# Routing in pieces between the gatings, ScalarE fills, and q/k parts stored once, in an attention and expert layer on eight cores

## The chip, the cores and the metric

The kernel runs on the 8 cores of one Trainium2 chip. All cores run the same program on their own 1024 tokens and exchange nothing. The time is the device time of the slowest core, in microseconds (us).

## The reference

`x` is (32, 256, 128) float32: 32 sequences of 256 tokens, width 128.

```python
xn = layernorm(x)
x + attention(xn) + experts(xn)

# attention: 16 heads of 8, each token looks at the last 64 (window), the first 63 from last_k_init, last_v_init
scores = einsum('blhd,blwhd->blwh', q, k_win) * 8 ** -0.5
out = einsum('blwh,blwhd->blhd', softmax(scores, axis=2), v_win).reshape(b, l, d) @ Wo.T

# experts: 32 of width 64 and a shared one of width 128
scores = sigmoid(h @ gate_w.T); sc = scores + gate_bias
# group score: sum of the two best of 4 experts; the best 4 of 8 groups are kept,
# then the best 8 experts; their scores, normalised to 2.5, are the combine weights
routed = sum_e combine[:, e] * (silu(h @ w_gate[e].T) * (h @ w_up[e].T)) @ w_down[e].T
shared = (silu(h @ sh_gate.T) * (h @ sh_up.T)) @ sh_down.T
```

## The kernel before

A core holds its tokens as two blocks of 512 (two sequences each). float32 products are made of three matmuls of high and low parts. Two experts of width 64 make one pair of 128 rows. There are 17 pairs (the last is the shared expert) and two blocks, so 34 **units**, unit n being pair n//2 of block n%2. A unit is a gate product, an up product (three matmuls each), and later a down product.

- **TensorE** runs the units in a loop written out by hand: `gate(n)`, what stands beside it, `up(n)`, `down`. `gate(n)` takes the bank that the up product of unit n-2 filled, so it waits until that was read. Beside the units stand, by tables: values (`V_AT`), the turned combine weights (`ROWS_AT`, "c"), the score maxima (`MAX_FROM`: two of 16 steps in each of eight units), their turned rows ("m"), and one **burst** per block (`ATT_AT`, units 19 and 33) in which all attention scores are made (L746), exponentiated on ScalarE and weighed with V (L769), eight steps u, with down products and combine casts between.
- **The combine cast** (L692) spreads a unit's weights over 128 rows in the one bank pC; VectorE multiplies the hidden state by it (L1207, `hidden_weighted`), and the next cast waits for that. ScalarE then makes the high part (L972), GpSimd the low part (L516), TensorE the down product.
- **Hidden state.** For units 0 to 5 (`EARLY`) ScalarE copies the up product (L956) and GpSimd multiplies (L511); from unit 6 on VectorE multiplies out of the bank (L1197, `hidden_up`).
- **Routing** (L1113 to L1167) is one chain of small VectorE operations ahead of the loop, over all 1024 tokens; `link` makes each step wait for the one before.
- **Attention stacks.** q and k are split into three bfloat16 parts. QS and KS hold 6 x 8 = 48 rows of part combinations per head. The parts go to DRAM and come back turned, on SyncE's queue (SP): `store_query_parts`, `store_key_parts`, then `load_stacks`. In DRAM there are six copies (`NR`), a row is 512 columns of one head's one element; a load moves pieces of 256 columns (192 for the shifted keys). `load_key_init` adds the 64 columns of the initial keys. Every stack load waits for all stores of its block, and the first max step of a sequence for its loads (`s_stk`) and the initial keys.
- **Fills.** QS is filled with the mask rows by VectorE (L1048), V cleared by GpSimd (L544, L547), the selection matrix SEL made by ScalarE (L949) before the layer norm.
- **normalise** (L1224 to L1230) divides the attention output on VectorE in three pieces; the pieces lie in banks that gate and up of the next units take, so these wait for it (`s_on`). Piece 0 stands between two hidden_weighted of the burst.

## Time and profile before

| | |
|---|---|
| runs, us | 165.17, 163.83, 175.61 (median 165.17) |
| profiled execution | 166.07 us, its span 164.3 us (core 1) |
| spans of the cores | 159.1 to 164.3 us |
| busy on core 1 | TensorE 84%, VectorE 74%, ScalarE 58%, GpSimd 53% |
| DMA | 13.44 MB, of 17264 packets 14814 under 2 KB |

The time of an execution holds 1.8 us beside the span. The span runs from the first to the last instruction of the slowest core. A busy TensorE is one that has matmuls in flight; its clock has two levels, 1.2 and 2.4 GHz, which the page gives as a granted clock of 0.5 and 1.0. In rows, an idle time stands in brackets with what ended it.

### The profile page before, as it was taken

Reading aid. Unit: us, or ns where it says so; the run is one execution under the profiler, and the core shown is the slowest. Engines: PE = TensorE matmul, PEld = TensorE weight load, DVE = VectorE, ACT = ScalarE, POOL = GpSimd, SP = SyncE. Lnnn points to the kernel's source line nnn. Section 1 sums busy time; section 2 is a strip of 40 time slices with the busy share of each in tenths; the row PEclk is TensorE's granted clock in tenths of the full one; section 3 lists DMA queues with packets and bytes.
Section 4 is the critical chain, followed back from the end, with each engine's and each line's share of the span. In section 5 each row is a group of like instructions: output and inputs, shape, how many; then the busy total and the mean of one; then the engine's idle time right before and its main releaser. Section 6 shows DMA issues by size and latency. Waiting matters only on the chain.

```text
span 164.3 us, 3824 instructions; the slowest of 8 cores (159.1 to 164.3 us)
## 1 busy us (share of the span) xinstructions
PE 138.7 (84%) x1490; PEld 101.9 (62%) x1490; DVE 122.1 (74%) x260; ACT 95.8 (58%) x175; POOL 87.0 (53%) x84
## 2 busy tenths in 40 slices
PE   6585999970399999989399869999999999699981
PEld 6474868740277666756277656667677767477750
DVE  5899999999929977885433986985788344447993
ACT  8973498980075553545868735423352766887830
POOL 8696769980056449339456534163091355366630
PEclk9955799997559999999999987999999999999999
DMA  4910329589999932003002989930010000000003
GB/s 133 240 35 0 96 48 341 88 168 125 126 125 196 393 104 80 4 0 108 0 6 69 128 80 143 129 97 0 0 54 0 0 12 0 4 4 4 2 4 128
DMA packets 17264, 13.44 MB, mean 82 GB/s; under 512 B 6495, under 2 KB 14814, under 8 KB 17246
## 3 DMA queue, kind: packets, MB, share of 16 engines
q1 hardware_dynamic: 16238, 10.64, 36.7%
q10 hardware_dynamic: 1008, 2.56, 5.8%
q8 instruction: 12, 0.20, 0.5%
q14 instruction: 6, 0.05, 0.2%
HBM read 9.27 MB, written 3.77 MB: 79 GB/s over the span
## 4 chain that ended last, share of the span: by engine, by line
PE 50%; DVE 36%; issue 5%; DMA 5%; SPq 1%; POOL 1%; ACT 0%; DVEq 0%
PE pR L588 7%; PE pR L589 6%; PE pR L590 6%; PE pC L692 5%; PE pF L655 5%; PE pO L588 4%; DVE KS L1058 4%; PE pR L769 4%; DVE RD L1229 3%; PE pF L746 3%; PE pO L589 3%; PE pO L590 3%; DVE HID L1207 3%; DMA QS<-MT 2%; DMA X<-x 2%
## 5 line engine op out<-in xcount | busy, mean ns | idle before, releaser
L516 POOL TENSOR_TENSOR HL<-HID,HH 128x512 fp32r<-128x512 f32 x34 | 43.8, 1287 | 49.3 <-ACT HH L972 49.3
L964 ACT ACTIVATE SG<-pR 128x512 f32<-128x512 f32 x28 | 16.7, 598 | 40.0 <-PE pR L590 39.9
L588 PE MATMUL pR<-xh,gu_hi 128*128 128x512 f32 x68 | 32.7, 481 | 8.0 <-DVE HID L1197 7.6
L1197 DVE TENSOR_TENSOR HID<-pR,SG 128x512 f32<-128x512 f32 x28 | 19.2, 690 | 20.0 <-issue 13.1
L1207 DVE TENSOR_TENSOR HID<-HID,pC 128x512 f32<-128x512 f32 x32 | 21.8, 681 | 10.9 <-PE pC L692 10.9
L589 PE MATMUL pR<-xl,gu_hi 128*128 128x512 f32 x68 | 27.7, 407 | 0.0
L590 PE MATMUL pR<-xh,gu_lo 128*128 128x512 f32 x68 | 27.4, 403 | 0.0
L972 ACT ACTIVATE HH<-HID 128x512 fp32r<-128x512 f32 x34 | 21.5, 633 | 9.8 <-DVE HID L1207 4.3
L1173 DVE TENSOR_REDUCE NM<-pF 128x4 f32<-128x512 f32 x32 | 20.5, 684 | 2.6 <-PE pF L655 2.5
L588 PEld LDWEIGHTS pR<-xh,gu_hi 128*128 128x128 f32 x68 | 13.6, 200 | 11.0 <-issue 8.0
L980 ACT ACTIVATE PT<-pF 128x512 f32<-128x512 f32 x32 | 17.3, 594 | 3.0 <-PE pF L746 3.0
L588 PE MATMUL pO<-HH,d_hi 128*128 128x512 f32 x34 | 17.1, 504 | 0.0
L692 PE MATMUL pC<-CTP,SEL 96*128 96x512 bf16 x32 | 12.4, 389 | 5.4 <-DVE HID L1207 5.3
L590 PEld LDWEIGHTS pR<-xh,gu_lo 128*128 128x128 f32 x68 | 13.2, 194 | 3.3
L493 POOL TENSOR_TENSOR gu_lo<-w_raw,gu_hi 128x512 fp32r<-128x512 f32 (+1 forms) x9 | 11.3, 1251 | 6.8 <-ACT gu_hi L865 6.8
L589 PEld LDWEIGHTS pR<-xl,gu_hi 128*128 128x128 f32 x68 | 13.4, 198 | 2.3
L589 PE MATMUL pO<-HL,d_hi 128*128 128x512 f32 x34 | 13.7, 402 | 0.0
L590 PE MATMUL pO<-HH,d_lo 128*128 128x512 f32 x34 | 13.6, 401 | 0.0
L746 PEld LDWEIGHTS pF<-QS,KS 128*128 128x128 bf16 x256 | 9.0, 100 | 5.3 <-issue 5.0
L746 PE MATMUL pF<-QS,KS 128*128 128x64 bf16 x256 | 10.6, 196 | 1.3 <-DMA QS<-MT 1.3
L655 PEld LDWEIGHTS pF<-KS,QS 128*64 128x64 bf16 x256 | 7.8, 112 | 6.1 <-issue 6.1
L769 PE MATMUL pR<-PT,V 128*32 128x64 f32 x512 | 10.9, 228 | 0.0
(140 smaller groups left out, 236.4 us busy)
## 6 DMA issues: line engine op xcount, KB each, us to landing
w_raw<-w_experts ACTq DMA_DIRECT2D x6, 384.0 KB, 4.8
QS<-q_dram SPq DMA_DIRECT2D x4, 384.0 KB, 12.2
KS<-k_dram SPq DMA_DIRECT2D x4, 384.0 KB, 13.9
KS<-k_dram SPq DMA_DIRECT2D x4, 288.0 KB, 12.3
w_raw<-w_experts SPq DMA_DIRECT2D x2, 384.0 KB, 6.6
q_dram<-QP SPq DMA_DIRECT2D x2, 384.0 KB, 5.1
k_dram<-KP SPq DMA_DIRECT2D x2, 384.0 KB, 6.0
X<-x SPq DMA_DIRECT2D x2, 256.0 KB, 3.8
```

The costliest lines, as they stand in the source:

```text
L516: pool.tensor_tensor(HL[:, n % HH_SLOTS, :], HID[:, n % HID_SLOTS, :], HH[:, n % HH_SLOTS, :].bitcast(f32), ALU.subtract).then_inc(s_hl, 1)
L588: nc.tensor.matmul(dst, hi, m_hi, start=start, stop=False)
L589: nc.tensor.matmul(dst, hi, m_lo, start=False, stop=False)
L590: return nc.tensor.matmul(dst, lo, m_hi, start=False, stop=stop)
L692: nc.tensor.matmul(pC[:, :], SEL[:, j * P:(j + 1) * P], CTP[:, b * TB:(b + 1) * TB], start=True, stop=True).then_inc(s_cb, 1)
L746: last = nc.tensor.matmul(dst[:, i * WIN:(i + 1) * WIN], KS[:, w % 2, h, s, (w // 2) * P:(w // 2 + 1) * P], QS[:, h, q0:q0 + WIN], start=T ...
L769: last = nc.tensor.matmul(dst[32 * g:32 * g + 32, cols], V[:, u, v0:v0 + HG * DH], p, start=i % 2 == 0, stop=i % 2 == 1)
L972: nc.scalar.activation(HH[:, n % HH_SLOTS, :], HID[:, n % HID_SLOTS, :], copy).then_inc(s_hh, 1)
L980: nc.scalar.activation(PT[:, k % 4, :], front("s", b, k)[:, :], ACT.Exp).then_inc(used("s", b, k)[0], 1)
L1173: v.tensor_reduce(NM[:, t, hg * HG:(hg + 1) * HG], front("max", b, k)[:, :].rearrange("p (h r) -> p h r", h=HG), AX.X, ALU.max, negate=Tru ...
L1197: v.tensor_tensor(HID[:, n % HID_SLOTS, :], up_bank(n)[:, :], silu_at(n), ALU.mult).then_inc(s_h1, 1)
L1207: v.tensor_tensor(h, h, pC[:, :], ALU.mult).then_inc(s_hid, 1)
```

## The change

- **Routing** is cut into six pieces. Unit n (0 to 5) on VectorE: hidden_up(n), then piece n. `EARLY` goes: all units are gated by VectorE; GpSimd's and ScalarE's part in units 0 to 5 goes.
- **Fills:** QS by ScalarE in two operations of 128x4096 ahead of the layer norm; V cleared by ScalarE after silu(0) and silu(1); SEL, now by one operation of 96x2048 after three small ones, after silu(2). The key fills 0 and 1 stand ahead of both front_low.
- **Stacks:** each part is stored once, as soon as it is made (six stores of 128 KB for a block instead of six with 1536 KB). The columns of Wq and Wk are ordered so that element comes before head; `GROUPS` loads 24, 16 and 8 rows from neighbouring parts. Block 0 loads both sequences in one go where rows allow: 12 loads, then 6 for the initial keys, all awaited before its first max step. Block 1: per sequence 10 transfers instead of 4. The parts of block 1 are stored ahead of the residual loads.
- **Tables:** bursts at units 17 and 33, maxima from 7 and 18, the other tables two or three earlier. In a burst the first cast stands ahead of the scores, the second behind `up`, the others at u+2 instead of u+1; VectorE does one hidden_weighted ahead of hidden_up, and all three pieces of normalise behind the last hidden_weighted.

```diff
-    PAIRS = [(0, 3), (3, 5), (5, 6)]
+    NPART = 3
+    GROUPS = ((0, 0, 0, 3), (3, 0, 1, 2), (5, 0, 2, 1))
-    EARLY = 6
-    ATT_AT = {19: 0, 33: 1}
+    ATT_AT = {17: 0, 33: 1}
-    FIRST_WEIGHTED = 9
-    PACE = ((1, 1), (1, 1, 0), (2,))
+    FIRST_WEIGHTED = 7
+    PACE = ((1, 1), (1, 0), (2,))
-    V_AT = {6: (0, 0), 7: (0, 1), 28: (1, 0), 29: (1, 1)}
-    ROWS_AT = {8: [("c", 0)], 17: [("m", 0)], 29: [("m", 1)]}
-    MAX_FROM = {9: 0, 20: 1}
+    V_AT = {3: (0, 0), 4: (0, 1), 26: (1, 0), 27: (1, 1)}
+    ROWS_AT = {6: [("c", 0)], 15: [("m", 0)], 27: [("m", 1)]}
+    MAX_FROM = {7: 0, 18: 1}
...
+            def store_parts(b):
+
+                for a in range(NPART):
+                    sp.wait_ge((s_p1, s_p2, s_p3)[a], 2 * b + 1)
+                    sp.dma_start(q_dram[b][a], QP[:, a, :]).then_inc(s_pst[b], 16)
+                    sp.wait_ge((s_p1, s_p2, s_p3)[a], 2 * b + 2)
+                    sp.dma_start(k_dram[b][NPART - 1 - a], KP[:, NPART - 1 - a, :]).then_inc(s_pst[b], 16)
+
+            def stacked(t, a0, n):
+
+                return t[a0:a0 + n].rearrange("a (d h) t -> (a d) h t", d=DH)
...
+                for r0, aq, ak, n in GROUPS:
+                    sp.dma_start(QS[rows(r0, n), :, own], stacked(q_dram[b], aq, n)[:, :, own],
+                                 max_dma_last_dim=2048).then_inc(sem, 16)
+                for r0, aq, ak, n in GROUPS:
+                    keys = stacked(k_dram[b], ak, n)
+                    for s in range(s0, s1):
+                        sp.dma_start(KS[rows(r0, n), 0, :, s, WIN:L],
+                                     keys[:, :, s * L:(s + 1) * L - WIN]).then_inc(sem, 16)
+                    sp.dma_start(KS[rows(r0, n), 1, :, s0:s1, :].rearrange("p h s r -> p h (s r)"),
+                                 keys[:, :, own], max_dma_last_dim=2048).then_inc(sem, 16)
...
-            pool.memset(V[:, 0:6, :], 0.0).then_inc(s_vz, 1)
             weights_low(0)
             weights_low(1)
-            pool.memset(V[:, 6:, :], 0.0).then_inc(s_vz, 1)
             front_part3(0, 0)
             front_part3(0, 1)
-            for n in range(EARLY):
-                early_hidden(n)
...
+            def fill_queries(h0, h1):
+
+                act.wait_ge(s_ident, 2)
+                nc.scalar.activation(QS[:, h0:h1, :].rearrange("p h (c q) -> p (h c) q", q=WIN),
+                                     ident[:, MASK_ROW:P].rearrange("p (a q) -> p a q", a=1)
+                                     .broadcast_to([P, (h1 - h0) * NT * 2, WIN]), copy).then_inc(s_qfill, 1)
...
             for n in range(UNITS):
                 silu(n)
-                if n < EARLY:
-                    up_copy(n)
+                if n < 2:
+                    clear_values(n * NU // 2, (n + 1) * NU // 2)
+                elif n == 2:
+                    selection()
...
-                if n >= EARLY:
-                    hidden_up(n)
-                for i, w in enumerate(weighted_at[n]):
+                first_weighted = 1 if n in ATT_AT else 0
+                for w in weighted_at[n][:first_weighted]:
                     hidden_weighted(w)
-                    if n in ATT_AT and i == BURST_WEIGHTED - 3:
-                        normalise(ATT_AT[n], 0)
+                hidden_up(n)
+                for w in weighted_at[n][first_weighted:]:
+                    hidden_weighted(w)
+                if n < len(routing):
+                    routing[n]()
...
-                    for piece in range(1, NP):
+                    for piece in range(NP):
                         normalise(ATT_AT[n], piece)
```

VectorE at the end of the routing, before the change (SB_ to MRP are routing, HID<-pR,SG is a gating, NM a score maximum, QKF the rest of q or k):

```order
L1160 SCALAR_TENSOR_TENSOR MR<-MS,den 128x256
L1164 CAST MRP<-MR 128x8x32
L1165 TENSOR_TENSOR MS<-MR,MRP 128x256
L1166 CAST MRP<-MS 128x8x32
L1167 TENSOR_TENSOR MRP<-MS,MRP 128x8x32
L1197 TENSOR_TENSOR HID<-pR,SG 128x512 x2
L1104 SCALAR_TENSOR_TENSOR QKF<-pO,QP 128x512
L1104 SCALAR_TENSOR_TENSOR QKF<-pO,KP 128x512
L1197 TENSOR_TENSOR HID<-pR,SG 128x512
L1173 TENSOR_REDUCE NM<-pF 128x4 x2
```

The same place with the change (L1191 is the gating, L1201 hidden_weighted):

```order
L1155 SCALAR_TENSOR_TENSOR MR<-MS,den 128x256
L1191 TENSOR_TENSOR HID<-pR,SG 128x512
L1161 CAST MRP<-MR 128x8x32
L1162 TENSOR_TENSOR MS<-MR,MRP 128x256
L1163 CAST MRP<-MS 128x8x32
L1164 TENSOR_TENSOR MRP<-MS,MRP 128x8x32
L1191 TENSOR_TENSOR HID<-pR,SG 128x512
L1170 TENSOR_REDUCE NM<-pF 128x4 x2
L1191 TENSOR_TENSOR HID<-pR,SG 128x512
L1201 TENSOR_TENSOR HID<-HID,pC 128x512
L1095 SCALAR_TENSOR_TENSOR QKF<-pO,QP 128x512
L1095 SCALAR_TENSOR_TENSOR QKF<-pO,KP 128x512
```

The first gating before is that of unit 6 and stands behind the whole routing. Now there is one gating after each piece, and the second parts of q and k of block 1 come after the first maxima.

TensorE at the start of the first burst, before the change (L746 scores, L692 casts, L588 to L590 an up product on pR and a down product on pO, L769 weighing):

```order
L746 MATMUL pF<-QS,KS 128x64 x16
L692 MATMUL pC<-CTP,SEL 128x512
L588 MATMUL pR<-xh,gu_hi 128x512
L589 MATMUL pR<-xl,gu_hi 128x512
L590 MATMUL pR<-xh,gu_lo 128x512
L692 MATMUL pC<-CTP,SEL 128x512
L588 MATMUL pO<-HH,d_hi 128x512
L589 MATMUL pO<-HL,d_hi 128x512
L590 MATMUL pO<-HH,d_lo 128x512
L746 MATMUL pF<-QS,KS 128x64 x16
```

With the change:

```order
L676 MATMUL pC<-CTP,SEL 128x512
L730 MATMUL pF<-QS,KS 128x64 x16
L572 MATMUL pR<-xh,gu_hi 128x512
L573 MATMUL pR<-xl,gu_hi 128x512
L574 MATMUL pR<-xh,gu_lo 128x512
L676 MATMUL pC<-CTP,SEL 128x512 x2
L572 MATMUL pO<-HH,d_hi 128x512
L573 MATMUL pO<-HL,d_hi 128x512
L574 MATMUL pO<-HH,d_lo 128x512
L730 MATMUL pF<-QS,KS 128x64 x16
```

The casts run one step further ahead: three stand before the second pair of scores where two stood.

## Rows read from the trace of the kernel before

**Rows 1.** Span and granted TensorE clock of each core.

```profile
core 0: 159.1 us, clock 0.957
core 1: 164.3 us, clock 0.927
...
core 3: 159.2 us, clock 0.946
```

**Rows 2.** TensorE in order of time, core 1: start us, us, engine, line, operation.

```profile
43.67 0.77 PE L588 MATMUL pR<-xh,gu_hi 128*128 128x512 f32 x1 [7.64 <-DVE HID L1197]
...
48.74 0.84 PE L655 MATMUL pF<-KS,QS 128*64 128x128 bf16 x16
...
95.96 0.39 PE L692 MATMUL pC<-CTP,SEL 96*128 96x512 bf16 x1 [1.94 <-DVE HID L1207]
...
101.88 0.64 PE L655 MATMUL pF<-KS,QS 128*64 128x128 bf16 x16
```

**Rows 3.** VectorE in order of time, core 1.

```profile
24.58 1.39 DVE L1113 TENSOR_TENSOR SB_<-SC,bias 128x256 f32<-128x256 f32 x1
...
32.34 1.21 DVE L1123 TENSOR_TENSOR g<-g 128x64 f32<-128x64 f32 x1
33.58 0.23 DVE L1124 TENSOR_TENSOR GS<-g 128x64 f32<-128x64 f32 x1
...
42.84 1.28 DVE L1197 TENSOR_TENSOR HID<-pR,SG 128x512 f32<-128x512 f32 x2
...
94.75 0.56 DVE L1230 TENSOR_TENSOR O<-O,RD 128x256 f32<-128x256 f32 x1
```

**Rows 4.** GpSimd in order of time, core 1, then core 0.

```profile
25.64 7.82 POOL L511 TENSOR_TENSOR HID<-HID 128x512 f32<-128x512 f32 x6
...
10.02 2.82 POOL L544 MEMSET V<- 128x3264 f32 x1
...
22.49 1.21 POOL L505 TENSOR_TENSOR KP<-QKF,KP 128x512 bf16<-128x512 f32 x1
```

**Rows 5.** TensorE in order of time: core 0 twice, then core 3.

```profile
15.76 0.50 PE L588 MATMUL pR<-xh,gu_hi 128*128 128x512 f32 x1 [2.89 <-POOL d_lo L493]
...
42.80 0.64 PE L655 MATMUL pF<-KS,QS 128*64 128x128 bf16 x16 [1.83 <-DMA KS<-k_dram]
...
43.93 0.64 PE L655 MATMUL pF<-KS,QS 128*64 128x128 bf16 x16 [1.00 <-DMA KS<-k_dram]
```

**Rows 6.** ScalarE in order of time, core 0.

```profile
2.15 5.75 ACT L949 ACTIVATE SEL<-ident 32x2048 bf16<-32x2048 f32 x3
...
20.30 0.38 ACT L905 ACTIVATE SC<-pC 128x256 f32<-128x256 f32 x1 [3.05 <-PE pC L626]
...
21.74 1.28 ACT L964 ACT_TABLE_LOAD   x1
```

**Rows 7.** SyncE's queue in order of time, core 0, then core 1.

```profile
23.93 2.21 SPq L406 DMA_DIRECT2D k_dram<-KP  x3
...
28.92 0.30 SPq L425 DMA_DIRECT2D QS<-q_dram  x1
...
87.96 0.34 SPq L425 DMA_DIRECT2D QS<-q_dram  x1
```

**Rows 8.** DMA issues: size, median us from issue to landing.

```profile
q_dram<-QP SPq DMA_DIRECT2D x2, 128.0 KB, 5.7
...
KS<-ki_dram SPq DMA_DIRECT2D x2, 96.0 KB, 4.0
QS<-MT SPq DMA_DIRECT2D x6, 16.0 KB, 3.0
```

**Rows 9.** Stretches of core 1: length, busy TensorE, its weight loads, VectorE, ScalarE, GpSimd, granted clock, DMA share, GB/s.

```profile
40.00:42.00 2.00, 0.00 (x0) 0.00 (x0) 1.80 (x6) 0.00 (x0) 0.00 (x0) 0.50 1.25 116
...
46.00:48.00 2.00, 2.00 (x7) 1.61 (x6) 0.38 (x1) 1.86 (x3) 1.49 (x2) 0.50 1.34 120
...
88.50:97.50 9.00, 7.06 (x170) 5.41 (x170) 7.22 (x14) 5.33 (x11) 3.92 (x4) 0.97 1.06 123
98.00:100.00 2.00, 2.00 (x35) 1.48 (x29) 1.62 (x5) 0.75 (x2) 1.13 (x1) 0.50 0.44 97
...
162.00:163.00 1.00, 0.00 (x0) 0.00 (x0) 0.00 (x0) 0.00 (x0) 0.00 (x0) 1.00 0.95 356
```

More of the change, by code:

```diff
@@ L144, in dram @@
             return nc.dram_tensor(name, shape, dt, kind="Internal").ap()
-        q_dram = [dram(f"q{b}_dram", [P, NR, TB], bf16) for b in range(NBLK)]
-        k_dram = [dram(f"k{b}_dram", [P, NR, TB], bf16) for b in range(NBLK)]
-        ki_dram = dram("ki_dram", [P, NR, WIN], bf16)
+        q_dram = [dram(f"q{b}_dram", [NPART, P, TB], bf16) for b in range(NBLK)]
+        k_dram = [dram(f"k{b}_dram", [NPART, P, TB], bf16) for b in range(NBLK)]
+        ki_dram = dram("ki_dram", [NPART, P, WIN], bf16)
         ident = sb("ident", [P, P])
@@ L435, in load_key_init @@
-            def load_key_init():
-                sp.wait_ge(s_kid, 16 * len(PAIRS))
-                for s in range(SEQ):
-                    sp.dma_start(KS[0:M_ROW, 0, :, s, 0:WIN], stacked(ki_dram)).then_inc(s_kis, 16)
+            def store_parts(b):
[4 more added lines that the diff above has]
+                    sp.dma_start(k_dram[b][NPART - 1 - a], KP[:, NPART - 1 - a, :]).then_inc(s_pst[b], 16)
@@ new lines, in stacked, with rows, load_stacks @@
+            def stacked(t, a0, n):
+                return t[a0:a0 + n].rearrange("a (d h) t -> (a d) h t", d=DH)
+            def rows(r0, n):
+                return slice(r0 * DH, (r0 + n) * DH)
+            def load_stacks(b, s0, s1):
+                own = slice(s0 * L, s1 * L)
+                sem = s_stk[b][s0]
+                for r0, aq, ak, n in GROUPS:
[8 more added lines that the diff above has]
+                                 keys[:, :, own], max_dma_last_dim=2048).then_inc(sem, 16)
@@ L441, in max_rows, with load_key_init @@
+            def load_key_init():
+                sp.wait_ge(s_kid, 16)
+                for s in range(SEQ):
+                    for r0, aq, ak, n in GROUPS:
+                        sp.dma_start(KS[rows(r0, n), 0, :, s, 0:WIN], stacked(ki_dram, ak, n)).then_inc(s_kis, 16)
             def max_rows(b):
@@ L476, in _ @@
                 sp.dma_start(XR[:, b, :], x_t[b]).then_inc(s_xr, 16)
-            store_query_parts(1)
-            store_key_parts(1)
             max_rows(0)
-            load_stacks(1)
+            sp.wait_ge(s_pst[1], 16 * NPST)
+            for s in range(SEQ):
+                sp.wait_ge(*ready("s", 0, 2 * NQ * (s + 1) - 1))
+                own = slice(s * L, (s + 1) * L)
+                sp.dma_start(QS[M_ROW:M_ROW + 3, :, own], QS[M_ROW + 3:M_ROW + 6, :, own]).then_inc(s_stk[1][s], 16)
+                load_stacks(1, s, s + 1)
             max_rows(1)
@@ L646, in max_scores @@
                 s, c = divmod(t, L // P)
-                if k % (NT * NG // SEQ) == 0:
+                if k == 0 or b > 0 and k % (NT * NG // SEQ) == 0:
                     pe.wait_ge(s_stk[b][s], 16 * NSTK[b])
-                    pe.wait_ge(s_kis, 16 * SEQ)
+                    pe.wait_ge(s_kis, 16 * SEQ * len(GROUPS))
                 for i in range(HG):
@@ L810, in _ @@
                 casts = list(weighted_at[n])
+                if downs and n not in ATT_AT:
+                    down(downs.pop(0))
+                for w in casts[:1]:
+                    combine_broadcast(w)
                 if n in ATT_AT:
@@ L813, in _ @@
                     scores(ATT_AT[n], 1)
-                elif downs:
-                    down(downs.pop(0))
-                for w in casts[:1]:
-                    combine_broadcast(w)
                 up(n)
+                if n in ATT_AT:
+                    for w in casts[1:2]:
+                        combine_broadcast(w)
                 if n == 0:
@@ L829, in _ @@
                     for u in range(NU):
-                        for w in casts[u + 1:u + 2]:
+                        for w in casts[u + 2:u + 3]:
                             combine_broadcast(w)
@@ L899, in front_part2 @@
                 act.wait_ge(*read("qk"[i], b))
-                nc.scalar.activation((QP, KP)[i][:, 1, :], QKF[:, i, :], copy).then_inc(s_p2, 1)
+                nc.scalar.activation(part(i, 1), QKF[:, i, :], copy).then_inc(s_p2, 1)
             def front_router():
@@ L1147, in route_experts @@
                 link(last)
+            def route_experts():
                 for t in range(NTA):
@@ L1265, in _ @@
             route_scores()
-            route_groups()
-            route_group_mask()
-            route_experts()
-            route_weights()
+            routing = (route_groups, route_top_groups, route_group_mask, route_experts, route_weights, route_parts)
             for n in range(UNITS):
```

129 lines of the change are left out of this document (48 added, 81 removed).

## The prediction

> **What bounds the kernel now.** I read the spans of the cores first. They spread from 159.1 to 164.3 us [rows 1], and the slowest sets the time, so the question is where core 1 loses 5.2 us against core 0. In TensorE's order of time the one long gap of core 1 ends at 43.67, when gate(8) starts after 7.64 us of idling, released by VectorE's gating [rows 2]. VectorE's own order shows why: routing starts at 24.58, and the first gating (unit 6) only at 42.84 [rows 3]. GpSimd's six multiplications of 25.64 to 33.46 [rows 4] lie over the first half; in that half a 128x64 operation takes 1.21 us, and one of the same size 0.23 us as soon as they are over [rows 3]. So routing is a chain that other work stretches.
>
> At that end TensorE starts at a granted clock of 0.50 [rows 9]. On cores 0 and 3 the next bound shows: the first max step waits for the key stacks until 42.80 and 43.93 [rows 5]. From that step to the end of the span it takes 116.3 and 115.3 us there, and 115.6 on core 1, which starts it at 48.74 [rows 1, 2, 5]. So the rest of the kernel is nearly rigid, and **the start of the first max step decides the time**.
>
> **Part 1, VectorE's chain.** Unslowed, the routing from GS at 33.58 to 42.84 is 9.3 us [rows 3]. The seven operations ahead of it took 9.0 us; GpSimd's multiplications go, so I cost them at 2.0 us (seven at 0.23 would be 1.6, seven at 1.21 are 8.5; the near end, as only the third parts of q and k are left on GpSimd beside them). Six gatings of half of 1.28 us are 3.8. Sum 15.1 us. It starts once silu(0) is there. On core 0 the sigmoid SC starts at 20.30, and gate(0), ahead of its product, started at 15.76 released by GpSimd's low part [rows 5, 6]. The V clear of 2.82 us [rows 4] ahead of that low part goes; against it ScalarE's fill is longer: three operations of 2048 columns took 5.75 us, so 8192 columns take about 7 us, 1 us later for the layer norm behind it. Net 1.2 us earlier: SC at 19.1, second parts to 20.1, table load 1.28 [rows 6], silu 0.5: 22.0. So routing ends at about 37, and combine rows, up(6) and gate(7) (0.6, 0.7, 0.7) bring TensorE to the first max step at 39. It stands at unit 7 now, two units earlier in the program. ScalarE has two clears of 2176 columns (2 us each by SEL's rate) and SEL (2.8 with the three small ones) in units 0 to 2, each about as long as VectorE's piece of the unit; 0.4 us of that shows. If GpSimd's operations hit the pieces after all, VectorE is late by 1 us for each hit.
>
> **Part 2, the stacks.** Third parts end on GpSimd at 23.7 on core 0 [rows 4]; there the stores end at 26.1 and the loads start at 28.92 [rows 7]. With SC 1.2 us earlier they end at about 22.4. One store of 128 KB is left behind them; it landed in 5.7 us in a queue of 1536 KB, and 16 KB took 3.0 us [rows 8]; I take 2.5. Loads start at **25**. They bring the same bytes: queries and odd keys 1.57 MB, now in 2 KB packets instead of 512 B, shifted keys 0.59 MB in 384 B, initial keys 0.20 MB. Small packets move 116 to 123 GB/s [rows 9]: 4.8 us for the shifted keys; initial keys under the 4.0 us of their landing [rows 8], say 2.5. The 1.57 MB take 12.9 us at that rate (if packets give nothing) and 4.4 us at the 356 GB/s of the output store [rows 9], whose packets are as large but go to 128 rows instead of 48. No row has large packets for 48 rows; I take the middle, 8.5, as the packet fits the one end and the rows the other. Sum 15.8, with bounds 11.7 and 20.2; landing 0.7. The first max step starts at **41.5** (37.5 to 46), 2.5 us behind TensorE's arrival: the stacks are what is late next.
>
> On the other hand the Trainium skill, SBUF — State Buffer, section "Door 1: The DMA port swizzle", says that a transfer is as fast as the SBUF ports that its partitions reach, 8 partitions to a port. By it rows 0 to 47 reach half of the ports, four of which serve 8 rows, and an estimate from its 435 GB/s for 16 ports gives 14.5 us instead of 15.8, so 1.3 us less in the sum.
>
> **Part 3, from there to the end.** 115.7 us (mean of the three cores) as before. Two more units lie between: six matmuls each, 1.4 us, so +2.8 (casts, maxima and downs only change places). The second parts of block 1 (1.2 us on VectorE) lay in the gap and now stand in the loop, where VectorE has no slack in the max units: +1.2. Clock: TensorE idles before the max step as on core 0, but has idled in parts of units 0 to 7 too: +0.6, by bounds 0 and the 2.9 us that 5.8 us at half clock cost on core 1.
>
> First burst: the idle of 1.94 us before 95.96, where the cast waited for a hidden_weighted queued behind piece 0 of normalise [rows 2, 3], goes, and with it a stretch at clock 0.50 [rows 9] that costs 1.7: -3.6. What is late next: all three pieces run in a row behind the last hidden_weighted, 9.7 us by the trace, and gate and up of the next two units need their banks; TensorE has 5.0 us of work before gate(18), 1.3 before up(18), about 1.5 before gate(19), so it waits some 2.6 us. Net **-1.0** (bounds -3.6 and +1.5). Second burst: piece 0 starts one step earlier and the tail is VectorE's chain: -0.6.
>
> Block 1's stacks: triggered at 87.96 [rows 7], moved in the 9 us to 97.5 [rows 9], needed at 101.88 [rows 2]: 4.4 us of cover. Ten issues instead of four take 3 us more but mostly overlap the moving, and the need comes 1 to 2 us sooner. I cost it at nothing; without the cover it would be 1 to 2 us. Part stores of block 1 pass ahead of the residual loads on SyncE; both land long before they are needed.
>
> **Sum.** 41.5 + 115.7 + 2.8 + 1.2 + 0.6 - 1.0 - 0.6 = 160.2 us of span on every core. With the 1.8 us beside the span that is 162.0, against the profiled 166.07. That execution stands 0.9 above the median 165.17, so I take off half of it: **161.5 us**. What the median of this kernel can tell from no change is about 2%, so 161.9 to 168.5 counts as no difference.
>
> **Rivals.**
>
> *The transfers hide* (chance 0.20). Large packets go at the high rate; TensorE's own arrival at 39 decides, 2.5 us less, and the burst gives 2 us more: 157.5 us. For it: the output store's 356 GB/s. Against: it does not write 48 rows.
>
> *Uneven engines* (0.22). A load of 24, 16 and 8 rows is not dealt to all 16 DMA engines alike: 24 rows to 12 engines, 8 rows to 8, so the busiest carries 2 + 1 + 1 = 4 rows where 48 rows put 3 on each. Then 15.8 becomes 21, the max step starts at 46.7, and the time is 166.7: no difference. Against: DMA share is high with 48 rows already [rows 9] and no row has such shapes. By the Trainium skill, DMA: Bandwidth & Descriptors, section "Why a DMA increments its semaphore by 16 and not by 1", the number of engines is the largest up to 16 that divides the outer sizes, which gives just this dealing; no trace here shows single engines.
>
> *Narrow loads cost by the piece* (0.08), the other side. 18 loads and each with a cost of its own: three narrow ones of 16 KB land 3.0 us after issue [rows 8] though they hold next to nothing. At 1.4 us a load in a row, 25 us plus landing put the max step at 51, and block 1's ten per sequence make TensorE wait 2 us after the burst: 173 us. It decides from a max step later than 48.5. Against: issues of about 0.5 us overlapped before.
>
> *The stall only moves* (0.05). VectorE is busy without a gap from 20 to 45 in both, GpSimd and ScalarE still touch it, and gatings that it did not do before delay gate(2) to gate(7) as much as gate(8) gains: 165 us.
>
> My forecast has 0.45, with its own range 159.5 to 163.5. Faster by over 2%: 0.28 of the forecast's 0.45 and the 0.20, so 0.48. Within 2%: 0.17, 0.22 and 0.05, so 0.44. Slower: 0.08. The range reaches from the quick transfers to the uneven engines, 157.5 to 167.5; outside lie the narrow loads and the edges.
>
> **What would show it.** The six multiplications and the idle before gate(8) gone; routing pieces of 1.5 to 2.5 us, ending near 37 on all cores, with spans within 2 us of each other; stack loads issued from 25 on; the first max step near 41.5, released by a DMA; GB/s above 150 while they run; from there 119 us to the end; the idle in the burst at the second cast kept, the one at the last gone, and short waits for normalise behind it. I am wrong if the max step waits beyond 45, if TensorE's clock stays at 0.5 through units 0 to 10, or if the cores still spread by 5 us.

## The result: 13% slower

The changed kernel takes **186.15 us** (median of 4 runs, 186.02 to 189.08), the kernel before 164.57 beside it. The ratio is 1.133, with a 95% interval of 1.124 to 1.141. The forecast was 161.5 with a range of 157.5 to 167.5, so it missed by 24.6 us and had the sign wrong. Medians here and below are of all executions; the ratios leave out those in which a group of cores ran slower than in the others.

The spans of the cores, from the view that [rows 1] show for the kernel before; all of them are longer now:

```profile
core 0: 182.6 us, clock 0.916
core 1: 184.4 us, clock 0.875
...
core 3: 180.3 us, clock 0.915
```

### The front came as forecast

Core 1 in order of time (start us, us, engine, line, operation, idle before and what ended it): ScalarE twice, VectorE twice, TensorE once.

```profile
2.15 7.11 ACT L934 ACTIVATE QS<-ident 128x4096 bf16<-128x4096 f32 x2
18.25 0.38 ACT L892 ACTIVATE SC<-pC 128x256 f32<-128x256 f32 x1 [1.80 <-PE pC L610]
...
21.67 0.69 DVE L1191 TENSOR_TENSOR HID<-pR,SG 128x512 f32<-128x512 f32 x1 [0.93 <-DVE SB_ L1104]
...
36.43 0.43 DVE L1164 TENSOR_TENSOR MRP<-MS,MRP 128x256 bf16<-128x256 f32 x1
...
37.00 1.06 PE L661 MATMUL pF<-identb,MRP 128*96 128x128 bf16 x8 [3.81 <-DVE MRP L1164]
```

The first gating stands at 21.67, where before it came at 42.84 [rows 3]. Routing ends at 36.9 (forecast 37), the fills take 7.1 us (7), the sigmoid starts at 18.25 (19.1). The idle of 7.64 us ahead of gate(8) [rows 2] is gone; what is left of it are the 3.81 us ahead of the turned combine weights (L661). TensorE is through gate(7) at 40.7, where 39 was forecast.

### The stacks did not

SyncE's queue on core 1, block 0's loads and then the first and the last but one of block 1's; it answers to [rows 7]:

```profile
23.50 1.29 SPq L414 DMA_DIRECT2D QS<-q_dram  x3
24.84 1.73 SPq L419 DMA_DIRECT2D KS<-k_dram  x2
...
38.84 14.39 SPq L429 DMA_DIRECT2D KS<-ki_dram  x6
...
99.07 2.20 SPq L414 DMA_DIRECT2D QS<-q_dram  x3
...
117.03 2.52 SPq L419 DMA_DIRECT2D KS<-k_dram  x1
```

And what TensorE waits for, the first max step of either block, where [rows 2] have 48.74 and 101.88 with no wait:

```profile
57.07 1.06 PE L639 MATMUL pF<-KS,QS 128*64 128x128 bf16 x16 [16.34 <-DMA KS<-ki_dram]
...
115.10 1.06 PE L639 MATMUL pF<-KS,QS 128*64 128x128 bf16 x16 [6.50 <-DMA KS<-k_dram]
```

The loads start at 23.50, earlier than the forecast's 25, and the max step comes **33.6 us** later, not 16.5. Core 1 is the far end there: over the eight cores this stretch is 30.3 to 33.6 us, with a median of 31.8. Block 1's stacks, costed at nothing, hold TensorE for 6.2 to 8.2 us on the eight cores. Both waits stand on every core (14.2 to 16.3 us for block 0), so this is no matter of one slow core.

Stretches of core 1 (columns as in [rows 9]; the last three are granted clock, DMA share, GB/s):

```profile
30.00:34.00 4.00, 2.96 (x11) 1.46 (x9) 3.83 (x23) 3.83 (x13) 0.86 (x1) 1.00 1.01 111
...
50.00:54.00 4.00, 0.00 (x0) 0.00 (x0) 0.00 (x0) 0.00 (x0) 0.00 (x0) 0.50 0.63 61
...
58.00:62.00 4.00, 4.00 (x26) 2.80 (x23) 2.97 (x6) 0.62 (x2) 0.00 (x0) 0.50 0.00 0
...
114.00:118.00 4.00, 2.90 (x21) 2.38 (x22) 1.39 (x3) 0.00 (x0) 0.00 (x0) 0.50 0.91 121
```

Three things to see. At 50 to 54 us nothing computes and the DMA engines are still only 0.63 busy at 61 GB/s: the transfer is the bound, but not with all its engines. While they are all busy (30 to 34), everything together moves no more than 111 GB/s; the forecast had put the large packets at 185. And TensorE runs at its lower level (0.50, 1.2 GHz) behind both waits.

### Where the time went, by stage

Medians over the eight cores of each profiled execution, in us, from TensorE's order of time: the start of block 0's first max step, from there to block 1's first max step, and from there to the end of the span. The fourth column is the second without the wait for block 1's stacks, so it tells how long TensorE takes until it arrives.

| kernel | front | to block 1's max | to the end | arrival |
|---|---|---|---|---|
| before | 44.9 | 52.8 | 62.4 | 52.8 |
| changed | 54.8 | 58.8 | 69.0 | 51.4 |
| e1: changed, stacks of before | 40.3 | 52.4 | 68.6 | 50.5 |
| e8: as e1, and burst of before | 40.3 | 53.8 | 67.1 | 53.8 |
| e2: 48-row loads | 48.0 | 55.1 | 68.5 | 51.4 |
| e3: 16-row loads | 50.0 | 56.2 | 68.4 | 51.4 |
| e4: 8-row loads | 64.6 | 64.6 | 70.7 | 51.4 |
| e5: 48 rows, split waits | 40.9 | 54.0 | 68.2 | 50.9 |
| e6: as e5, burst of before | 40.7 | 53.8 | 67.2 | 53.5 |
| e7: as e2, initial keys first | 49.0 | 55.1 | 68.2 | 51.4 |
| e9: block 0 cut, block 1 whole | 58.0 | 54.6 | 68.2 | 51.4 |
| e11: as e8, routing wait filled | 39.9 | 51.8 | 67.2 | 51.8 |

Between the changed kernel and e1 lie 21.3 us: 14.5 in the front, 6.4 up to block 1's max step, 0.4 behind it.

### The profile page after: what moved, and what is told of

It is laid out like the page before. It is cut to its first block, busy times and chain, and to the rows that moved or that the text cites. A ratio compares the mean times of both kernels' runs of the same rounds, so it can differ in the third digit from the quotient of the medians.

```text
span 184.4 us, 3844 instructions; the slowest of 8 cores (180.3 to 184.4 us)
## 1 busy us (share of the span) xinstructions
PE 142.1 (77%) x1490; PEld 103.3 (56%) x1490; DVE 115.5 (63%) x264; ACT 99.3 (54%) x174; POOL 72.5 (39%) x76
## 4 chain that ended last, share of the span: by engine, by line
PE 43%; SPq 18%; DVE 16%; DMA 9%; ACT 6%; issue 5%; POOL 1%; DVEq 0%
SPq L429 7%; PE pR L572 6%; PE pR L574 6%; PE pR L573 6%; DMA KS<-k_dram 5%; SPq L421 5%; SPq L419 4%; PE pF L639 4%; PE pC L676 4%; ACT QS L934 4%; PE pO L572 3%; DVE HID L1201 3%; DMA KS<-ki_dram 3%; PE pO L573 2%; PE pO L574 2%
## 5 line engine op out<-in xcount | busy, mean ns | idle before, releaser
L959 ACT ACTIVATE SG<-pR 128x512 f32<-128x512 f32 x34 | 20.3, 597 | 58.1 <-PE pR L574 58.1
L1191 DVE TENSOR_TENSOR HID<-pR,SG 128x512 f32<-128x512 f32 x34 | 23.4, 691 | 22.4 <-PE pR L574 12.6
L572 PE MATMUL pR<-xh,gu_hi 128*128 128x512 f32 x68 | 34.0, 501 | 2.1 <-ACT SG L959 1.2
L1201 DVE TENSOR_TENSOR HID<-HID,pC 128x512 f32<-128x512 f32 x32 | 21.8, 682 | 12.1 <-PE pC L676 12.1
L639 PE MATMUL pF<-KS,QS 128*64 128x128 bf16 x256 | 11.6, 240 | 22.8 <-DMA KS<-ki_dram 16.3
L573 PE MATMUL pR<-xl,gu_hi 128*128 128x512 f32 x68 | 28.4, 417 | 0.0
L574 PE MATMUL pR<-xh,gu_lo 128*128 128x512 f32 x68 | 28.3, 416 | 0.0
L639 PEld LDWEIGHTS pF<-KS,QS 128*64 128x64 bf16 x256 | 8.8, 121 | 29.6 <-issue 29.6
L676 PE MATMUL pC<-CTP,SEL 96*128 96x512 bf16 x32 | 13.1, 410 | 4.3 <-DVE HID L1201 4.3
L574 PEld LDWEIGHTS pR<-xh,gu_lo 128*128 128x128 f32 x68 | 13.7, 201 | 3.4
L573 PEld LDWEIGHTS pR<-xl,gu_hi 128*128 128x128 f32 x68 | 13.9, 204 | 2.2
```

Of the source, the lines that this page charges most:

```text
L572: nc.tensor.matmul(dst, hi, m_hi, start=start, stop=False)
L573: nc.tensor.matmul(dst, hi, m_lo, start=False, stop=False)
L574: return nc.tensor.matmul(dst, lo, m_hi, start=False, stop=stop)
L639: last = nc.tensor.matmul(dst[half * WIN:(half + 1) * WIN, i * P:(i + 1) * P], QS[:, h, q0:q0 + WIN], KS[:, half, h, s, c * P:(c + 1) * P] ...
L676: nc.tensor.matmul(pC[:, :], SEL[:, j * P:(j + 1) * P], CTP[:, b * TB:(b + 1) * TB], start=True, stop=True).then_inc(s_cb, 1)
L959: nc.scalar.activation(silu_at(n), gate_bank(n)[:, :], ACT.Silu).then_inc(s_sg, 1)
```

## The experiments

Theory A: a load is dealt by its number of rows, and 24 or 8 rows don't reach all 16 DMA engines. B: each load has a price. C: the larger packets or the new layout are slow in themselves.

### e1: the change with the stacks of before

Six copies are stored, and three loads bring each sequence of block 0 (with block 1's copy of mask rows, four), as in the kernel before.

```diff
-    GROUPS = ((0, 0, 0, 3), (3, 0, 1, 2), (5, 0, 2, 1))
+    PAIRS = [(0, 3), (3, 5), (5, 6)]
...
-            load_stacks(0, 0, SEQ)
-            load_key_init()
+            load_key_init()
+            for s in range(SEQ):
+                load_stacks(0, s, s + 1)
```

> The change with the part stores and stack loads of the kernel before (six copies in DRAM, 48 rows in a load, 8 loads, initial keys ahead of them); routing in pieces, fills, tables and bursts as changed. If the loads alone made the change slower, the first max step (57.1 us after the change, 48.7 on core 1 before) comes at 42 to 45 us, the 6.5 us wait behind the first burst goes, and the time is 160 to 164 us. If something else in the change costs (ScalarE's fills, the new order of the bursts), it stays above 170 us.

Measured: 165.59 us, ratio 1.002 (0.997 to 1.006); the max step comes at 40.3, sooner than expected, and the time is 1.6 us above the expected 160 to 164. Core 2, the slowest, whose load of q starts later than the changed kernel's:

```profile
27.95 0.30 SPq L423 DMA_DIRECT2D QS<-q_dram  x1
...
41.13 0.64 PE L642 MATMUL pF<-KS,QS 128*64 128x128 bf16 x16 [0.72 <-DMA KS<-k_dram]
```

That is 13.2 us from this load to the max step (16.9 from the initial keys, which go ahead at 24.2), since only the initial keys and sequence 0 are awaited there; on the other seven cores the step waits for no load at all. So **the stacks are the whole loss**, and the rest of the change, together, is worth nothing that can be measured.

### e2, e3, e4: the way the 48 rows are cut

All keep the change's layout, packets and awaiting of both sequences. e2 stores six copies and e3 four, so that one load holds 48 or 16 rows.

```diff
 e2  GROUPS = ((0, 0, 0, 6),)
 e3  GROUPS = ((0, 0, 0, 2), (2, 2, 2, 2), (4, 0, 1, 2))
 e4  GROUPS = ((0, 0, 0, 1), (1, 1, 1, 1), (2, 2, 2, 1), (3, 0, 1, 1), (4, 1, 2, 1), (5, 0, 2, 1))
```

> The change with six copies of the parts in DRAM in its new order (element before head), each copy stored by its own 128 KB store, so that one load brings 48 rows: 4 loads and 2 for the initial keys instead of 12 and 6. Packets are as after the change. From the first stack load to the first max step the change took 33.6 us. Theory A, rows dealt unevenly to the DMA engines (4 rows on the busiest, here 3): 25 us. Theory B, each narrow load has its own cost: 15 us or less. Theory C, the new order in DRAM or the large packets are slow to read: stays at 33 us. The stores are twice as many, so the loads start about 1.5 us later.

> The change with four copies in DRAM instead of three (part 0 twice), so that the 48 rows come in three groups of 16 rows instead of 24, 16 and 8. As many loads (12 and 6), the same packets and bytes. Theory A (even dealing, 3 rows on each engine): first load to first max step 25 us instead of 33.6. Theory B (cost by the load): 33 us as before. Theory C (order in DRAM): 33 us.

> The change with six groups of 8 rows: 24 loads and 12 for the initial keys, the same packets and bytes. Theory A (8 engines carry everything, 6 rows each instead of 4): first load to first max step 50 us instead of 33.6. Theory B (cost by the load, twice as many): 60 us or more. Theory C: 33 us.

Measured: 175.23 us (ratio 1.060, 1.053 to 1.068), 178.01 (1.077, 1.070 to 1.085) and 206.08 (one run). First load and first max step on the slowest core of each, e2, e3, e4:

```profile
25.74 0.33 SPq L418 DMA_DIRECT2D QS<-q_dram  x1
48.01 1.06 PE L645 MATMUL pF<-KS,QS 128*64 128x128 bf16 x16 [6.78 <-DMA KS<-ki_dram]
```

```profile
23.19 1.28 SPq L419 DMA_DIRECT2D QS<-q_dram  x3
50.35 1.06 PE L646 MATMUL pF<-KS,QS 128*64 128x128 bf16 x16 [9.96 <-DMA KS<-ki_dram]
```

```profile
24.04 2.66 SPq L414 DMA_DIRECT2D QS<-q_dram  x6
65.01 1.06 PE L639 MATMUL pF<-KS,QS 128*64 128x128 bf16 x16 [23.72 <-DMA KS<-ki_dram]
```

From the first load to the max step that is 22.3 us (6 loads), 27.2 (18), 33.6 for the change (18) and 41.0 (36). One stretch each of e2 (in the time of its large packets) and of e4:

```profile
34.00:38.00 4.00, 0.28 (x3) 0.31 (x4) 3.40 (x7) 0.57 (x2) 1.99 (x2) 0.93 1.34 126
```

```profile
50.00:54.00 4.00, 0.00 (x0) 0.00 (x0) 0.00 (x0) 0.00 (x0) 0.00 (x0) 0.50 0.59 68
```

The share falls to about half with 8-row loads, which speaks for A, though 41.0 is less than the 50 that A gave for e4 (B gave 60). C falls, as the same layout and packets cost 22.3 us when cut into whole loads. e3 and the change have as many loads and, but for one more stored copy, differ in the dealing alone: 6.4 us, or 5.1 in the medians over the cores (26.7 and 31.8). But e2 alone is 5.8 us over the forecast's 16.5: while its large packets move, the engines carry 126 GB/s, as they did with before's small ones (116 to 123 [rows 9]). And e3 against e2 shows 4.9 us that A doesn't explain (4.5 in the medians). Some 2.4 us of that are an earlier start, at 23.2 against 25.6, as e3 stores fewer copies; its max step comes 2.0 us later.

Other bytes pass in the same stretch: core 6 of e2 moves 3.29 MB from 26 to 48 us, of which the stacks are 2.36. The rest is a load of weights (0.39 MB) and the first part stores of block 1, which stand ahead of the residual loads now. No run takes them away, so what they cost is not known.

### m1 and m2: transfers by themselves

Ten lone transfers each, behind the output of the split version (e5), one awaited before the next begins.

> Edit: the split version with ten lone transfers behind the output, each waited for before the next; its time is not compared, only the ten stretches are read. (1) 48 rows of 16 KB from the q store, 2 KB packets, 0.79 MB; (2) the same shape from the expert weights; (3) 128 rows of 6 KB, 2 KB packets; (4) 48 rows, 17 x 512 bytes; (5) 128 rows, 12 x 512 bytes; (6) two loads of 32 rows x 12 KB to rows 0 to 63; (7) the same to rows 0 to 31 and 64 to 95; (8) 24, (9) 16, (10) 8 rows of 16 KB. If the number of receiving rows sets the rate, (1) and (2) run at 110 to 140 GB/s and (4) no slower, and (3) and (5) at over twice that. If the packet size sets it, (1) to (3) run at 200 GB/s or more and (4), (5) near 120. If the source's layout did it, (1) is slower than (2). If port spread matters, (7) is faster than (6). If a load is dealt by its number of rows, (8) shows a DMA share of at most 0.75 of the 16 engines, (9) up to 1.0, (10) at most 0.5, and (10) takes as long as (9) with half the bytes; if dealing doesn't matter, (8) to (10) take 3 : 2 : 1 times one another.

Stretches of m1 on core 0, from the first to the last quarter of a microsecond in which bytes move (columns as above): transfers (1), (3), (4), (5), (6), (8), (9) and (10).

```profile
162.25:168.75 6.50, 0.00 (x0) 0.00 (x0) 0.00 (x0) 0.00 (x0) 0.00 (x0) 0.53 0.76 121
178.50:181.75 3.25, 0.00 (x0) 0.00 (x0) 0.00 (x0) 0.00 (x0) 0.00 (x0) 0.50 0.75 242
183.25:186.75 3.50, 0.00 (x0) 0.00 (x0) 0.00 (x0) 0.00 (x0) 0.00 (x0) 0.50 0.74 119
188.75:192.25 3.50, 0.00 (x0) 0.00 (x0) 0.00 (x0) 0.00 (x0) 0.00 (x0) 0.50 0.80 225
193.50:197.75 4.25, 0.00 (x0) 0.00 (x0) 0.00 (x0) 0.00 (x0) 0.00 (x0) 0.50 0.88 187
205.25:208.25 3.00, 0.00 (x0) 0.00 (x0) 0.00 (x0) 0.00 (x0) 0.00 (x0) 0.50 0.54 131
210.00:212.00 2.00, 0.00 (x0) 0.00 (x0) 0.00 (x0) 0.00 (x0) 0.00 (x0) 0.50 0.63 131
214.00:215.75 1.75, 0.00 (x0) 0.00 (x0) 0.00 (x0) 0.00 (x0) 0.00 (x0) 0.50 0.30 75
```

The same 0.79 MB take 6.5 us to 48 rows, 4.25 to 64 and 3.25 to 128: **to fewer and longer rows the same bytes take longer**. These transfers do not tell the number of rows from the bytes in each. Taken from the weights, (2), it is 6.25 us, so the layout in memory is not it; in 512-byte packets, (4) and (5), it is 3.5 us for 0.42 MB to 48 rows and 3.5 for 0.79 MB to 128, so the packet isn't either. A load of 8 rows takes nearly the time of one of 16 with half the bytes, at half the share.

> Edit: the split version with ten stretches of lone loads behind the output, each awaited before the next; its time is not compared. 0.79 MB to 48 rows in 2 KB packets: (1) one load of 48 rows, (2) three of 16, (3) 24 + 16 + 8 as in the change, (4) six of 8, (5) eight loads of all 48 rows and 2 KB a row. 0.42 MB in 512-byte packets: (6) one of 48, (7) three of 16, (8) 24 + 16 + 8, (9) six of 8. (10) 24 + 16 + 8 to rows 0 to 47 and again to rows 64 to 111. The lone 48-row load took about 6.2 us before. If dealing by rows is the cost, (1) and (2) take the same, (3) 4/3 of it and (4) twice it, with a DMA share of 0.5; (5) takes what (1) does. If each load has a price of its own, (2) is 0.8 us longer than (1) and (5) 2 to 3 us longer. If dealing matters only with small packets, (3) and (4) are as (1), and (8), (9) show 4/3 and twice of (6).

Stretches of m2 on core 0: one load of 48 rows, three of 16, the change's 24 + 16 + 8, six of 8, and eight loads of all 48 rows with 2 KB a row.

```profile
166.50:173.00 6.50, 0.00 (x0) 0.00 (x0) 0.00 (x0) 0.00 (x0) 0.00 (x0) 0.52 0.85 121
175.00:181.00 6.00, 0.00 (x0) 0.00 (x0) 0.00 (x0) 0.00 (x0) 0.00 (x0) 0.50 0.97 131
183.00:191.25 8.25, 0.00 (x0) 0.00 (x0) 0.00 (x0) 0.00 (x0) 0.00 (x0) 0.50 0.72 96
193.50:205.50 12.00, 0.00 (x0) 0.00 (x0) 0.00 (x0) 0.00 (x0) 0.00 (x0) 0.50 0.50 66
208.00:212.50 4.50, 0.00 (x0) 0.00 (x0) 0.00 (x0) 0.00 (x0) 0.00 (x0) 0.50 0.84 175
```

On cores 0, 3 and 6 the change's cut takes 8.25 to 8.75 us against 6.25 to 6.5 for the whole load and 6.0 to 6.75 for three of 16 (4/3 of 6.5 is 8.7), and six loads of 8 take 11.75 to 12.25. The 512-byte packets give the same picture: 3.25 to 3.5 us, 3.0 to 3.5, 4.25 to 5.25, 6.25 to 6.5. The change's cut to rows 0 to 47 and again to 64 to 111 takes 15.5 to 17.25 us, twice the one. **For lone transfers theory A is settled**, in size too: about 4/3 and nearly twice. B has no price here: three loads are as quick as one, and eight loads of short rows are quicker, which no theory had foreseen. The Trainium skill, DMA: Bandwidth & Descriptors, section "Why a DMA increments its semaphore by 16 and not by 1", deals a load to the largest number of engines up to 16 that divides its outer size; the measured shares of 0.72 for 24 + 16 + 8 and 0.50 for 8 rows agree.

### e5 and e7: split waits, and the order of the queue

```diff
 e5 against e2
-            load_stacks(0, 0, SEQ)
             load_key_init()
+            for s in range(SEQ):
+                load_stacks(0, s, s + 1)
-                if k == 0 or b > 0 and k % (NT * NG // SEQ) == 0:
+                if k % (NT * NG // SEQ) == 0:
```

e7 only puts `load_key_init()` ahead.

> Edit: as the 48-row version, but the initial keys are loaded first, then sequence 0, then sequence 1, each in one load of q and one of k, and each half of the first maxima waits for its own loads only (512-byte packets again). If the wait for everything at once was a cost of its own, the loads start near 25.7, initial keys (0.3 MB) and sequence 0 (1.57 MB, half of what stands behind the first 1.9) are there some 13 to 14 us later, so the first max step starts near 39.5 to 41 in place of 48.0, the second half does not wait over 1 us, and the time falls from 175.2 to 163 to 167 (span lower by 7 to 9 us, and at 0.5 clock less). If only the sum of bytes counts (the same queue has to empty before TensorE can run on), the second half waits for what the first saved and the time stays at 172 to 176.

> Edit: the 48-row version with the initial keys ahead of the stacks and everything else as there: the first max step still waits for all of block 0's loads. It separates the order of the queue from the split of the waits. If the split is what gains, the max step stands where the 48-row version has it, 47 to 49 us, and the time is within 1.5 us of 175.2. If the initial keys at the end of the queue were the cost (many small rows behind large ones), it starts 2 us or more earlier.

Measured: e5 169.15 us (ratio 1.027, 1.017 to 1.037), e7 176.64 (2 runs). Core 0 of e5:

```profile
41.30 1.07 PE L646 MATMUL pF<-KS,QS 128*64 128x128 bf16 x16 [0.91 <-DMA KS<-k_dram]
```

e5's max step starts at 40.9 in the median, e7's at 49.0. So awaiting both sequences at once costs 7 us of front on top of everything else, and the order of the queue nothing. (e5's packets are of 512 bytes again, which made no difference in m1.) The 14.5 us of front between the changed kernel and e1 are thus 6.8 up to e2, 7.1 from there to e5, and 0.6. e5's time fell by 6 us to 169.15, which is above the expected 163 to 167: each block-1 wait stayed at 2.9 to 4.2 us, and on core 1 block 0's at 3.91.

### e6 and e8: the order of the burst

```diff
+                    scores(ATT_AT[n], 0)
+                    scores(ATT_AT[n], 1)
...
                 for w in casts[:1]:
                     combine_broadcast(w)
-                    scores(ATT_AT[n], 0)
-                    scores(ATT_AT[n], 1)
...
-                        for w in casts[u + 2:u + 3]:
+                        for w in casts[u + 1:u + 2]:
...
+                    if n in ATT_AT and i == BURST_WEIGHTED - 3:
+                        normalise(ATT_AT[n], 0)
...
-                    for piece in range(NP):
+                    for piece in range(1, NP):
```

e6 is this on e5, e8 on e1.

> Edit: the split version with the burst's order as before the change (down projections and casts, and the softmax's normalising put where it stood), the tables as changed. The prediction credited the new order with 1.0 us (bounds -1.5 to +3.6). Trace of the changed kernel: the burst from scores to gate(18) took 18.2 us against 21.9 before, of which part is the clock. If the order is what saved it, this version is 1 to 3.6 us slower than the split version; if the smaller stretch came from the tables or the clock, within 0.7 us of it.

> Edit: the change with the stores and loads of before and with the burst's order of before; what is left of the change is the routing in pieces, the two moves to ScalarE and the tables. The split version lost 2.9 us by the new burst order (169.15 against 166.27), although the burst itself became 1 to 2 us shorter: there the stacks of block 1 then came 3.5 us too late and the clock stayed at 0.5 for some microseconds behind the waits. With before's stacks the wait for block 1 was 1.6 to 1.8 us with the new order. If waits and clock are what the new order loses by, this kernel shows none over 0.5 us and no clock below 1.0 there, and is 0.5 to 2 us faster than 165.6, that is 163.5 to 165. If the order is slower in itself, it is 2.5 us or more faster; if the forecast's gain of 1.0 for the order was right, it is 1 us slower, 166.5.

Measured: e6 166.27 us, ratio 1.009 (1.002 to 1.017), so 2.9 us faster than e5 and not slower. Core 0's first max step of block 1, e5 and then e6:

```profile
96.19 0.64 PE L646 MATMUL pF<-KS,QS 128*64 128x128 bf16 x16 [3.48 <-DMA KS<-k_dram]
```

```profile
94.19 0.64 PE L646 MATMUL pF<-KS,QS 128*64 128x128 bf16 x16 [0.47 <-DMA KS<-k_dram]
```

The table shows what the order does. With the new one TensorE arrives at block 1's max step 2.6 us sooner (50.9 against 53.5), there waits 2.9 to 4.2 us for stacks that are no earlier, and then needs 1.0 us more to the end. So the gain is turned into a wait.

e8 took 164.22 us beside a kernel before of 164.78 (medians; its ratio of 1.012, 1.003 to 1.021, rests on the two lowest of 17 runs of before, 161.38 and 162.72). Against e1, arrival is 3.3 us later and there is no wait on any core; to the max step that leaves 1.4 us more, and 1.5 us less behind it. By the times e8 is 1.4 us quicker than e1's 165.59, taken in another measurement, and so within what was expected. Core 0's first max step of block 1 in e1, then core 1 at 91 to 96 us, e1 and e8:

```profile
92.35 0.64 PE L642 MATMUL pF<-KS,QS 128*64 128x128 bf16 x16 [1.84 <-DMA KS<-k_dram]
```

```profile
91.00:96.00 5.00, 2.98 (x22) 2.24 (x22) 4.67 (x13) 2.24 (x5) 2.78 (x3) 0.71 1.13 149
```

```profile
91.00:96.00 5.00, 5.00 (x107) 3.71 (x104) 4.64 (x16) 4.55 (x9) 2.80 (x3) 1.00 0.64 107
```

In e1 TensorE stands idle there (2.98 of 5 us busy) and its clock falls; in e8 it works through at 1.00. The median cores are done at nearly the same time, at 161.5 and 161.2. **The new order is worth 3.3 us on TensorE and nothing at the end**, with before's stacks, and it costs some 2 us with the new ones in whole loads (e5's median core ends at 163.6, e6's at 161.5; 2.9 us by the times).

### e9: block 0 cut, block 1 whole

```diff
-    GROUPS = ((0, 0, 0, 6),)
+    GROUPS = (((0, 0, 0, 3), (3, 3, 3, 2), (5, 5, 5, 1)), ((0, 0, 0, 6),))
```

> Edit: block 0's stacks loaded in groups of 24, 16 and 8 rows as in the change, block 1's in one group of 48 rows (six stored copies as in the 48-row version). It splits the cost of the groups over the blocks. If block 1's late stacks cost their wait and the clock behind it on top of block 0's, the time is 178.5 to 181.5, nearer the change's 186.15 than the 48-row version's 175.23 by no more than block 0's longer wait (some 6 to 9 us of first max step) allows. If block 1's wait only takes up slack that is lost anyway, it is within 1.5 us of 186.

Measured: 186.5 us (2 runs), by its time a miss. By stages it is none: the stretch to block 1's max step is 54.6 instead of 58.8 us, so cutting block 1's loads costs **4.2 us**, and 0.8 more behind it. The front is 3.2 us longer than the change's, since six copies are stored ahead of the loads (first load at 25.6) and the cut loads then take 32 us. The slowest core, with a front of 60.6, sets the time. Core 0:

```profile
57.81 1.06 PE L645 MATMUL pF<-KS,QS 128*64 128x128 bf16 x16 [17.43 <-DMA KS<-ki_dram]
```

### e10 and e11: what the clock is worth

```diff
 e10, on the change
+                if k == 0:
+                    for _ in range((50, 20)[b]):
+                        nc.tensor.matmul(dst[:, 0:P], ident[:, :], ident[:, :], start=True, stop=True)
```

e11 is e8 with 15 such products ahead of the wait for the routing.

> Edit: the change, with 50 products of the identity by itself ahead of block 0's wait for the stacks and 20 ahead of block 1's, into a bank that the next step overwrites; they stand in time that TensorE idles anyway. Everything else as in the change. If the clock at 0.5 behind the waits is part of the loss, the granted clock is 1.0 from some 47 us on and at block 1's first maxima, the first max step stays at 55 to 57 us, and the time falls by 3 to 6 us, to 180 to 183. If the clock costs nothing of its own there, it stays at 186 (or rises by the fills that overrun).

> Edit: the kernel with before's stacks and burst, with 15 products of the identity ahead of TensorE's wait for the routing (3.8 us idle at 33 to 37 us, clock at 0.5 from 36 to about 40 in the trace of the change with before's stacks). If the clock falls for that idle time, it stays at 1.0 to the first max step, the six products of the gate behind it take 1.4 in place of 2.7 us, and the kernel is 0.5 to 1.3 us faster than without them, 162.5 to 164. If something else is late there (the stacks come at 40 anyway), it is the same within 0.4 us.

Measured: e10 186.47 us, no gain, and an expectation missed. Stretches of e10 and then of the changed kernel, both core 0:

```profile
46.00:50.00 4.00, 4.00 (x38) 4.00 (x37) 0.00 (x0) 0.00 (x0) 0.00 (x0) 1.00 0.64 70
58.00:62.00 4.00, 3.86 (x41) 2.51 (x39) 4.00 (x8) 2.94 (x5) 0.92 (x1) 0.80 0.19 66
```

```profile
46.00:50.00 4.00, 0.00 (x0) 0.00 (x0) 0.00 (x0) 0.00 (x0) 0.00 (x0) 0.50 0.64 67
58.00:62.00 4.00, 4.00 (x28) 2.50 (x28) 4.00 (x7) 2.35 (x4) 0.50 (x1) 0.67 0.15 53
```

The products did raise the clock to 1.00, but they ran out 2.5 to 7.0 us too soon, and it fell again: on core 1 at 55, ahead of the max step at 58.16, on core 0 at 56, just behind the max step at 55.16. So e10 does not price block 0's clock. The table gives an estimate: behind any long wait the arrival is 51.4, in e1 50.5, so about **0.9 us**. The clock was back at 1.00 within 2 us of the max step in e1 and 6 us behind it in the changed kernel (core 1 of both); no run tests this price by itself. Ahead of block 1's max step e10 had the clock at 1.00 and gained nothing either: with the products done it still waited there 0.7 to 2.9 us, and took 70.0 us from that step to the end. The stacks of block 1 land when they land. **A wait for a transfer swallows what a faster engine saves.**

e11: 163.90 us (13 runs, 162.73 to 166.83). Stretch of core 0, e8 and then e11:

```profile
34.00:38.00 4.00, 1.41 (x10) 1.34 (x11) 2.31 (x6) 0.32 (x1) 0.86 (x1) 0.61 1.25 123
```

```profile
34.00:38.00 4.00, 3.62 (x34) 3.29 (x33) 2.55 (x6) 0.57 (x1) 1.10 (x2) 1.00 1.25 126
```

The clock stays at 1.00 and the median core is done 1.5 us sooner (159.7 against 161.2), but the slowest one waits 4.33 us for block 0's stacks and ends at 164.2 (this execution took 165.98 us, more than most of e11's). In time it can't be told from e8, nor from the kernel before. No version here beats the kernel before by more than a measurement tells.

## Why the prediction was wrong

In the median core the span is 183.0 us where 160.2 were forecast. Some 13 us of the difference lie ahead of the first max step (54.8 against 41.5) and 9 behind it (127.7 against 118.7).

**Part 1, VectorE's chain: right.** Every mark of it lies within 1.7 us. The stall of core 1 went, and with before's stacks (e1) the spans lay at 160.7 to 162.0 us instead of 159.1 to 164.3.

**Part 2, the transfer term: wrong, and decisive.** The term of 15.8 us for the stacks, with 0.7 for landing, was mis-sized: core 1 takes 33.6 us from the first load to the max step (31.8 in the median core) instead of 16.5. Of the 17.1 us:

- 5.8 us are missing already with whole loads (e2: 22.3). The 1.57 MB of large packets were costed at 8.5 us, the middle between the two ends; at the 121 GB/s of a lone 48-row load they take 13.0. So 4.5 us is the packet's supposed gain, which isn't there. The sum also holds nothing for the other 0.9 MB that pass beside the stacks; their price is not known. The row of 356 GB/s that gave the quick end is the output store, which takes 128 rows out of SBUF and writes to none, and loads to 128 rows take about half the time of loads to 48 for the same bytes, with either packet (m1). The row that was "nearest" by its rows was the right one, and the middle was no estimate.
- 5 to 9 us are the uneven dealing: 27% to 40% by m2, of 22.3, and 5.1 to 6.4 us by e3 against the change. The prediction had this rival, with the mechanism right, at 0.22 and with a result of "no difference", because it multiplied the optimistic 15.8. With 22.3 as base it would have given a max step at 55.
- The remaining 2 to 6 us go with the number of loads in the kernel (e3 against e2: 12 more loads, 4.9 us, of which 2.4 come with the earlier start). Lone loads show no such price, so the mechanism **stays open**; other transfers run at the same time there, and the order in which rows and engines are served differs.

The bound of 20.2 us that closed the range held neither the dealing nor the pieces. Each was priced as a rival by itself on the forecast's own base; in the kernel they came together. The rival on the other side (max step at 51, 173 us) had the sign right for a cause that is at most a third of it.

By the Trainium skill, SBUF — State Buffer, section "Door 1: The DMA port swizzle", rows 32 to 63 share the ports of rows 0 to 31, while rows 64 to 95 have others. The lone transfers to rows 0 to 63 and to rows 0 to 31 with 64 to 95 both took 4.25 us on core 0, but each of these loads reaches eight ports by that page, so if they were served one behind the other, they do not test it. The prediction's estimate from the page, 14.5 us for 2.36 MB, is 163 GB/s; the lone 48-row load ran at 121 GB/s and the whole 48-row stack took 22.3 us, and these measurements decide.

**Part 3, block 1's stacks at nothing: wrong.** They cost 6.2 to 8.2 us of waiting, 4.2 of which are the cut (e9). The rest is that the cover of 4.4 us was spent: with the new burst TensorE arrives 3.3 us sooner, so that even before's stacks are 1.6 to 2.3 us late in e1. "Without the cover 1 to 2 us" was right for those stacks alone. The working put the sooner need at 1 to 2 us and took the issues as hidden.

**Part 3, the rigid rest: near in size, but not by its terms.** From the max step to the end 118.7 us were forecast. The changed kernel takes 127.7, with block 1's wait in it; e1, with 1.6 to 2.3 us of such a wait, takes 121.0, and e8, with none, 120.8, so 5.5 to 5.7 more than before's 115.3. The two more units, the second parts and the clock (+4.6) stand against e8's +5.5; the rest is open. The burst's -1.0 and the tail's -0.6 are not there at the end: the order saves 3.3 us on TensorE, near the bound of -3.6, and gives it all back.

**Would the rest have been right?** Not either. With before's stacks the max step starts at 40.3 (forecast 41.5) and the slowest span is 162.0 (160.2), but the time is 165.59, level with before. The front gains 4.6 us in the median core, and what lies behind it takes 5.7 longer. And core 1's 5.2 us were read as what the change would save, while the median core of before is done at 160.4 and that of e1 at 161.5. In another execution e1's cores spread from 160.6 to 163.8 us again: unevenness between cores is not one stall.

## What to carry to other kernels

Before loads are recut, ask what sets their rate: here it went with the number and length of the rows that receive and with how many engines a load is dealt to, and the size of packets did not matter. 48 rows as one load or three of 16 are dealt evenly; 24, 16 and 8 are not, and they cost a third more. Where no row has the case at hand, take the bound whose shape is nearest for the forecast, apply the rivals on top of it together, and give the max step a wait for what it needs, not for all.
